# A chunk's column totals: eight windowed products, or one wide product and eight small additions

**Profile.** How to read it: one execution, slowest core, us unless ns; L and a number is a source line. 1 busy time by engine, 2 the same in 40 slices (tenths; PEclk the granted TensorE clock), 3 DMA queues, 4 the chain that set the end, 5 groups by cost and what they waited for, 6 DMA issues and landing times. The chain is left out here.

```text
span 4098.9 us, 75293 instructions
## 1 busy us (share of the span) xinstructions
PE 3299.7 (81%) x19146; PEld 2580.6 (63%) x19147; DVE 1938.1 (47%) x6898; ACT 1586.6 (39%) x3224; POOL 3023.5 (74%) x3332
## 2 busy tenths in 40 slices
PE   1488767777776777776769999999999999999998
PEld 1366555555555555555547777777777777777776
DVE  6333222222222222322256666666666666666665
ACT  5433222222222222222234444444444444444443
POOL 6667777777777777777567777777777777777773
PEclk6555565555556555555579999999999999999998
DMA  6233332333333333333234544544454444444552
GB/s 165 78 83 82 79 79 78 79 78 79 82 80 78 78 78 78 78 79 78 72 108 138 145 142 138 138 138 137 138 143 136 140 138 138 139 139 138 142 142 76
DMA packets 390065, 446.29 MB, mean 109 GB/s; under 512 B 111768, under 2 KB 314734, under 8 KB 390000
## 3 DMA queue, kind: packets, MB, share of 16 engines
q0 software_dynamic: 100096, 205.20, 19.9%
q1 hardware_dynamic: 276940, 233.83, 19.3%
q10 hardware_dynamic: 12964, 6.53, 0.5%
HBM read 387.05 MB, written 58.21 MB: 109 GB/s over the span
## 5 line engine op out<-in xcount | busy, mean ns | idle before, releaser
L515 POOL DMA_INDIRECT attention_t<-source_rows,attention_idx x1548 | 1479.6, 956 | 457.1 <-issue 451.0
L515 POOL DMA_INDIRECT gin_hs<-h_rows,gin_idx x1500 | 1425.5, 950 | 443.8 <-issue 443.2
L695 PE MATMUL gin_sums<-gin_hot,gin_hs 128*128 128x40 f32 x3136 | 685.2, 412 | 0.0
L695 PEld LDWEIGHTS gin_sums<-gin_hot,gin_hs 128*128 128x128 f32 x3136 | 670.7, 329 | 22.3 <-issue 21.7
L1235 ACT ACTIVATE attention_tT<-attention_pre_ps 128x512 f32<-128x512 f32 x392 | 234.1, 597 | 901.5 <-PE attention_pre_ps L1119 901.5
L1119 PE MATMUL attention_pre_ps<-attention_evT,attention_w_edge 128*128 128x512 f32 x784 | 420.3, 619 | 2.6 <-DMA attention_evT<-in_edge_attr_cols 2.6
L1142 PE MATMUL attention_sc_q<-attention_qw,attention_tT 128*128 x3136 | 413.9, 276 | 0.0
L1142 PEld LDWEIGHTS attention_sc_q<-attention_qw,attention_tT 128*128 128x128 f32 x3136 | 392.3, 197 | 0.0
L1176 PE MATMUL attention_sum_ps<-attention_e_hot,attention_t 128*128 128x96 f32 x3136 | 376.4, 279 | 0.0
L689 PE MATMUL gin_sums<-gin_zeros 1*128 1x264 bf16 x98 | 36.2, 369 | 422.2 <-DMA gin_hs<-h_rows,gin_idx 288.3
L1176 PEld LDWEIGHTS attention_sum_ps<-attention_e_hot,attention_t 128*128 128x128 f32 x3136 | 360.4, 193 | 12.3 <-issue 0.2
(11 more groups left out here) (185 smaller groups left out, 5098.5 us busy)
## 6 DMA issues: line engine op xcount, KB each, us to landing
attention_evT<-in_edge_attr_cols SPq DMA_DIRECT2D x196, 512.0 KB
attention_t<-source_rows,attention_idx POOLq DMA_INDIRECT x1548
gin_hs<-h_rows,gin_idx POOLq DMA_INDIRECT x1500, 2.6
attention_qw<-qk_cols SPq DMA_DIRECT2D x98, 160.0 KB
attention_cw<-qk_bias_cols SPq DMA_DIRECT2D x98, 132.0 KB
attention_fade<-fades SPq DMA_DIRECT2D x98, 132.0 KB
gin_x<-in_x SPq DMA_DIRECT2D x98, 128.0 KB, 2.2
residual_rows<-gin_r SPq DMA_DIRECT2D x98, 128.0 KB, 2.1
```

Of the source, the lines that this page charges most:

```text
L515: gp.indirect_dma_start(out=out[:, k, :], out_offset=None, in_=rows[:, :], compute_op=op, in_offset=bass.IndirectOffsetOnAxis(ap=idx[:, k: ...
L695: mm = pe.matmul(sums[j][:, bass.ds(off, WIN)], hs[bk.k][:, k, :], hot[j][:, k, :], start=False, stop=True, skip_group_check=True)
```

**Starting point.**

- median of 3 runs: 4102.18 us
- lowest and highest: 4095.14 and 4103.33 us
- profiled execution, its own time: 4100.52 us
- its span: 4098.9 us
- TensorE matmuls busy: 3299.7 us (81%)
- VectorE busy: 1938.1 us (47%)
- ScalarE busy: 1586.6 us (39%)
- GpSimd busy: 3023.5 us (74%)

**Task.**

```python
h = relu(layernorm(x))
x = x + gin(h)          # neigh = segment_sum(h[src], dst), then two 128x128 layers
h = relu(layernorm(x))
# second layer: attention over the edges of each node
h = layernorm(h) * gamma + beta
t = gelu(concat([h[src], edge_vector], 1) @ Wt + bt)
q = h[dst] @ Wq + bq
k = t @ Wk + bk
attn = sum(k * q, -1, keepdims=True) * edge_type / sqrt(128)
m = segment_max(attn, dst)
e = exp(attn - m[dst])
s = segment_sum(e, dst)                    # the totals that the change is about
a = e / (s[dst] + 1e-16)
x = x + gelu(segment_sum(a * (t @ Wv + bv), dst))
```

**Change tried.** The clearing product on `tot_ps` and the eight products with run-time offsets go. One product of the ones with all eight blocks' pair sums writes 320 columns of `tot_ps`, eight windows of 40 side by side. VectorE then adds each window to its place in the running totals, one addition after the other, since windows may overlap. The row of steps in the same bank moves from column 264 to column 320.

```diff
--- before.py
+++ after.py
@@ -988,7 +988,7 @@
         xm_bank, row_bank = st.ps("xm_bank"), st.ps("row_bank")
         sum_ps, tot_ps = st.ps("sum_ps"), st.ps("tot_ps")
         bank = [xm_bank, row_bank]
-        steps_row, attn = tot_ps[:, SPAN:SPAN + WIN], row_bank[:, SPAN:SPAN + COLS]
+        steps_row, attn = tot_ps[:, CW:CW + WIN], row_bank[:, SPAN:SPAN + COLS]
         end_ps = xm_bank[:, 0:MT * (D + 1)].rearrange("p (t n) -> p t n", t=MT)
         w = {"capped": st.sem("w_capped"), "tables": st.sem("w_tables"), "spread": st.sem("w_spread")}
         held = st.sem("held")
@@ -999,7 +999,7 @@
         wgt_in = st.sem2("wgt_in")
         names = ("pre_ps", "tT_sb", "t_ps", "t_sb", "sc_q", "miss", "biased", "prod", "score", "attn", "masked", "xm", "xm_ps",
                  "bm", "bm_ps", "mold", "raised", "mnew_ps", "mdiff", "kept", "fade", "below", "e_hot",
-                 "t_used", "sums_ps", "faded", "added", "sfaded", "sadded",
+                 "t_used", "sums_ps", "faded", "added", "sfaded", "placed", "sadded",
                  "pairs", "took", "end_ps", "den", "rden", "end_gelu", "end_sum")
         s = {k: st.sem("a_" + k) for k in names}
         src = a["src_chunks"]
@@ -1169,7 +1169,6 @@
                         wait(pe, s["sadded"], c)
                         wait(pe, s["miss"], c + 3 if bk.base is not None else min(c + 3, NCH))
                         pe.matmul(sum_ps[:, 0:QSPAN], zeros[0:1, 0:P], zeros[:, :], start=True, stop=True, skip_group_check=True)
-                        pe.matmul(tot_ps[0:33, 0:SPAN], zeros[0:1, 0:33], zeros[:, 0:SPAN], start=True, stop=True, skip_group_check=True)
                         offs = [inside(pe, reg) for reg in pe_regs[bk.k]]
                         for b, off in enumerate(offs):
                             for k in range(b * SUB, (b + 1) * SUB):
@@ -1180,11 +1179,8 @@
 
                     def totals(bk):
                         wait(pe, s["pairs"], bk.c + 1)
-                        for b, reg in enumerate(pe_regs[bk.k]):
-                            off = inside(pe, reg)
-                            mm = pe.matmul(tot_ps[0:33, bass.ds(off, WIN)], g["ones"][:, 0:33], pairs[:, b, :],
-                                           start=False, stop=True, skip_group_check=True)
-                        mm.then_inc(s["sums_ps"], 1)
+                        pe.matmul(tot_ps[0:33, 0:CW], g["ones"][:, 0:33], pairs[:, :, :].rearrange("p b n -> p (b n)"),
+                                  start=True, stop=True).then_inc(s["sums_ps"], 1)
 
                     def end_products(e):
                         c = e.c
@@ -1341,8 +1337,15 @@
                         wait(v, s["sums_ps"], c + 1)
                         wait(v, s["faded"], c + 1)
                         v.tensor_tensor(nodes, nodes, sum_ps[:, 0:SPAN], ALU.add).then_inc(s["added"], 1)
-                        wait(v, s["sfaded"], c + 1)
-                        v.tensor_tensor(total, total, tot_ps[32:33, 0:SPAN], ALU.add).then_inc(s["sadded"], 1)
+                        load_bases(v, block_regs, g, c)
+                        for b in range(BPC):
+                            some = rows[32:33, bass.ds(window(v, block_regs[b]), WIN)]
+                            if b == 0:
+                                wait(v, s["sfaded"], c + 1)
+                            else:
+                                wait(v, s["placed"], (BPC - 1) * c + b)
+                            v.tensor_tensor(some, some, tot_ps[32:33, b * WIN:(b + 1) * WIN],
+                                            ALU.add).then_inc(s["placed"] if b < BPC - 1 else s["sadded"], 1)
 
                     def block_maxima(bk):
                         c = bk.c
```

**Forecast.** The prediction took GpSimd's gathers, 20.24 us a chunk, to bound the second sweep. With 0 us over 98 chunks and 2 to 4 us more in the drain it forecast 4104 us, range 4095 to 4114 us.

**Outcome.** The kernel now needs 4.9% more time.

The kernel after takes 4300.15 us (median of 8 runs, 4290.26 to 4303.5), the kernel before 4097.67 us (median of 8, 4091.94 to 4103.33). The ratio is 1.0492, with a 95% interval of 1.0481 to 1.0503: 202 us more, about 2.07 us for each of the 98 chunks.

A forecast was written before the change was run, and what follows sets the result against it.

The forecast's parts named there:

- held by GpSimd's gathers: Second sweep: GpSimd issues indirect gathers one after the other, 1.25 us each, a chunk every 20.24 us.
- That saving: TensorE, per chunk: short passes and clearing product go, one 320-column product comes; net 0.1 to 0.6 us less.
- the idle time before the clearing product: TensorE, each chunk: idle time counted into the net saving of 0.1 to 0.6 us; no separate size given.
- VectorE's additional time: VectorE, per chunk: eight chained additions and a load of eight registers replace one addition, about 2.3 us more.
- so the addition is hidden: VectorE's step: the additions stand ahead of the running maxima, where it idles 5.74 us, so they cost nothing.
- the steady state stays at 20.24 us a chunk: Second sweep: the pace per chunk does not change, 0 us over 98 chunks.
- The drain: After the last gather: two chunks of additions at 2.3 us, less some 0.5 us each on TensorE; 2 to 4 us.
- The slower way that was named: VectorE traffic lengthens gathers or delays the index list: 0.2 us a chunk, 20 us, 4123 us; slower by over 0.2%: 0.18.

**Why the prediction was wrong.**

The prediction was 4104 us, in a range of 4095 to 4114; measured were 4300.15 us, 4.9% slower.

**Main cause.** The eight additions stand ahead of the block maxima in VectorE's step, and TensorE waits for those maxima in the middle of its own step. In the kernel after it is idle there 153.8 us in all, some 1.6 us a chunk. Behind this wait TensorE's granted clock falls, in 74 of the 81 steps between 2200 and 4000 us: over that stretch it is 0.89 against 0.98 before, and the part of a step from the maxima's products (line 1158) to the spreading of the running maxima (line 1164) takes 8.33 us in place of 6.24 in the mean (over 7 us in those 74 steps, 6.1 us in the others). The levels are the two of 2.4 and 1.2 GHz: two passes of 512 columns take 1.02 us at the one and 1.92 us at the other. It is shown by a kernel with all eight additions in their place and five products nobody reads in TensorE's wait: its clock is 1.00 there and it takes 4110.44 us, 1.0025 times the kernel before (1.0015 to 1.0035). So about 190 of the 202 us are the low clock, and what the longer VectorE stretch costs by itself is within the remaining 10 us.

The Trainium skill ("TensorE: Matmul & The Clock Gate", "HAM oscillation — how this bites in real kernels") describes a kernel in which TensorE waits in each turn of a loop and each time its clock is throttled to half. The trace agrees in that, with the granted clock 0.78 over the 7.67 us behind a wait of 1.64 us. It differs in two things: the wait is for VectorE and not for a transfer, and TensorE comes out of it at full speed and slows down only some 1.5 us later.

**What was right.** The kernel before is held by GpSimd's gathers, 20.24 us a chunk. With the wide product alone the kernel took 4101.27 us, ratio 1.0003 (0.9994 to 1.0013), so that TensorE's saved time is worth nothing there. That saving was put at 0.1 to 0.6 us a chunk. By busy time it is 0.76 + 0.28 - 71.2 / 98 = 0.3 us, and the shortest part of a step from line 1164 to line 1158 went from 12.47 to 12.26 us, 0.21 us less. The upper end of that range didn't follow from its rows: 1.04 us less 0.7 to 1.0 us is 0.0 to 0.3 us, and the idle time before the clearing product, which was to give the rest, is 0.0 in the row. VectorE's additional time was put at 2.3 us and is 2.19 us in the step read.

**The step that failed first: "so the addition is hidden".** The prediction let the 2.3 us more on VectorE cost nothing. It read that off VectorE's idle time of 5.74 us before it raises the running maxima. That wait ends when TensorE has turned the block maxima, but TensorE can turn them only when VectorE has made them: the deadline of the additional work is the start of those products (line 1158), not the end of the wait behind them. And the step read was one in which TensorE had itself waited 2.76 us for gathers. In a step without such a wait the maxima were ready only 0.56 us before TensorE took them, so 2.2 us of work could not hide there.

**The step that failed second: "the steady state stays at 20.24 us a chunk".** Even with the wait a step at full clock is 20.13 us: 14.04 us up to the maxima's products, which VectorE sets, and 6.09 us behind them. The gathers would still have set the pace. The prediction gave the clock no term: it took TensorE's speed as given. The wait lowers its clock, the step grows to 22.29 us, and now the cycle between VectorE and TensorE sets the pace; GpSimd waits 166.4 us for index lists, 9.5 us before.

**The drain** was put at 2 to 4 us. No run isolates it, so its size isn't shown. With the additions moved behind the block maxima the kernel took 4105.13 us, 6 us more than the kernel before run beside it (4099.34 us; ratio 1.0007, 0.9997 to 1.0017), which leaves room for it and doesn't prove it.

**The slower way that was named** was lengthened gathers or a late index list, 4123 us. The gathers kept their length (954 against 956 ns). The lists did come late, but as a consequence of the longer step: with the same additions behind the block maxima GpSimd waits 9.5 us for lists, as before, and the kernel's time can't be told from that of the kernel before.

**The halves don't add up.** The wide product alone changes nothing, the eight additions alone take 4249.06 us (one run), both together 4300.15 us. VectorE sets the part of a step up to the maxima's products, 14.04 us in both, so 0.3 us less of work on TensorE is 0.2 us more of idle time (153.8 against 133.0 us in all). The clock falls in 74 of 81 steps rather than in 53 of 83 and is 0.89 rather than 0.92. That the additional idle time is what makes it fall more often is argued and not shown by a run of its own.

**What to carry to other kernels.**

Work added to an engine with much idle time is hidden only up to the deadline of what the next engine takes from it; read that deadline in a step where the other engine waits for nothing, at the start of its consuming instruction. Where the work opens a new wait of TensorE, price the products behind the wait at both levels of the clock before the sum is closed: a step that fits at full clock may not at half. Here the same eight additions, put behind the result that TensorE waits for, cost nothing that can be told apart (ratio 1.0007, 0.9997 to 1.0017), against 4.9%.

**What the runs showed of the hardware.**

- More work made the kernel faster: three unread products a chunk on TensorE brought 4300.15 us down to 4142.83 us, five to 4110.44 us.
- At one place of a step, the fall of the clock depends steeply on the idle time in front of it. With waits of 1.23 to 1.76 us before the maxima's products it fell in 74 of 81 steps (the kernel after); with 1.03 to 1.45 us in nearly all steps, in 53 of 83 (the eight additions alone, one run); with 0.80 to 0.99 us in nearly all, in 20 of 88 (three unread products); with 0.35 to 0.53 us, in none of 86 (five). In the kernel with four of the additions, with at most 0.45 us, it was 3 of 89. The Trainium skill ("TensorE: Matmul & The Clock Gate", "Part 1: The HAM clock gate (the "warmup" mystery)") says that the array's clock has two levels and that recent activity picks one. The trace agrees: the part of a step from the maxima's products (line 1158) to line 1164 took about 6.1, 7.6 or 9.1 us in the kernel after, by how much of it ran at the lower level.
- Neither the sum of the idle time nor the length of one wait decides it by itself. The kernel with the wide product alone waits 128.8 us for gathered rows and its clock is 0.98; the one with the eight additions alone waits 133.0 us for maxima and its clock is 0.92. In the kernel with the additions moved, none of 35 waits of 0.70 to 1.83 us ahead of the turning of gathered rows (line 1115) was followed within 6 us by slow passes of 512 columns. In the kernel before, 18 of 30 such waits of 2.24 to 3.24 us were; there the gathers set the pace. What makes the place matter stays open.
- The clock doesn't fall at the wait but some way behind it: in one step of the kernel after, the products that started in the first 1.4 us after the wait still ran at full speed (0.43 us for two passes of 129 columns), and from then on they slowed down, to 1.92 us in place of 1.02 for two passes of 512 columns.
